# Another order of work in the scan's input stage, late divisions by the inverse root, and earlier output products in one normalisation

## What was changed

Three parts. In `scan_inputs` the list of tiles, the list of takes and the programs of ScalarE and VectorE get another order; the operations stay the same. The late divisions are done as a root on ScalarE (inverse root, then its square) and a refinement of three operations on VectorE, where there were a reciprocal and a product. In the normalisation ahead of the cross attention, TensorE makes the output products of chunk 2 before the means of chunks 0 and 1, and those of chunk 3 ahead of the variances of 0 and 1; VectorE and ScalarE follow in pairs of chunks. Other normalisations keep their order.

```diff
# norm, TensorE
+            else:
+                assert arriving == (2, 3)
+                arrive(2)
+                means(0)
+                means(1)
+                arrive(3)
+                variances(0)
+                variances(1)
+                means_of_arrived(2)
+                means_of_arrived(3)
+                variances(2)
+                variances(3)
...
# norm, VectorE
+                centre_chunk(0)
+                centre_chunk(1)
+                arrives.add(dve, 2)
+                finish(0)
+                arrives.add(dve, 3)
+                finish(1)
+                centre_arrived(2)
+                centre_arrived(3)
+                finish(2)
+                finish(3)
...
# norm, ScalarE
+            if arrives and len(arriving) < NCH:
+                for pair in ((0, 1), (2, 3)):
+                    for c in pair:
+                        square(c)
+                    for c in pair:
+                        root(c)
...
# project
-                if pending and name == "dve" and n == min(own, banks):
-                    pending.normalise(eng)
+                if pending and n == min(own, banks):
+                    (pending.normalise if name == "dve" else pending.invert)(eng)
...
# scan_inputs, tiles of TensorE
-    order = [(kind, h, m) for kind, h, tiles in (("xm", 0, CI), ("xm", 1, CI), ("out", 0, C if earlier else 0),
-                                                 ("out", 1, C if earlier else 0), ("z", 0, CI), ("low", 0, 1),
-                                                 ("delta", 0, CI), ("C", 0, 1), ("low", 1, 1),
-                                                 ("delta", 1, CI), ("C", 1, 1), ("B", 0, 1), ("B", 1, 1),
-                                                 ("z", 1, CI), ("du", 0, QT), ("du", 1, QT)) for m in range(tiles)]
+    OUT = C if earlier else 0
+    order = [(kind, h, m) for kind, h, tiles in (
+        ("xm", 0, range(CI)), ("xm", 1, range(CI - 1)), ("low", 0, range(1)), ("xm", 1, range(CI - 1, CI)),
+        ("delta", 0, range(CI)), ("out", 0, range(OUT)), ("low", 1, range(1)), ("C", 0, range(1)),
+        ("delta", 1, range(CI)), ("out", 1, range(OUT)), ("z", 0, range(CI)), ("C", 1, range(1)), ("B", 0, range(1)),
+        ("B", 1, range(1)), ("du", 0, range(QT)), ("z", 1, range(CI)), ("du", 1, range(QT))) for m in tiles]
...
# scan_inputs, ScalarE
-            take_xm(0)
-            take_xm(1)
-            silu_u(0)
+            for m in range(CI):
+                take_xm(0, m)
+            take_xm(1, 0)
+            silu_u(0, 0)
+            silu_u(0, 1)
+            take_xm(1, 1)
+            silu_u(0, 2)
+            take_xm(1, 2)
+            silu_u(0, 3)
+            take_low(0)
+            take_xm(1, 3)
+            magnitude_of(0, 0)
+            magnitude_of(0, 1)
+            silu_u(1, 0)
+            silu_u(1, 1)
+            magnitude_of(0, 2)
+            magnitude_of(0, 3)
+            positive_of(0, 0)
+            positive_of(0, 1)
+            silu_u(1, 2)
+            silu_u(1, 3)
+            exponential(0)
+            squares(0, (0, 1))
+            take_low(1)
+            squares(0, (2,))
+            positive_of(0, 2)
+            positive_of(0, 3)
+            squares(0, (3,))
+            for m in range(CI):
+                magnitude_of(1, m)
+            exponential(1)
+            squares(1, (0, 1))
+            for m in range(CI):
+                positive_of(1, m)
+            squares(1, (2, 3))
             take_z(0)
-            take_low(0)
-            magnitude_of(0)
-            silu_u(1)
-            exponential(0)
-            squares(0, range(ROOM))
-            positive_of(0)
-            take_low(1)
-            magnitude_of(1)
-            squares(0, range(ROOM, PAIRS))
-            exponential(1)
-            positive_of(1)
             take_b(0)
             take_b(1)
-            squares(1, range(PAIRS))
+            take_du()
             take_z(1)
             first_products()
...
# scan_inputs, VectorE
-            convolve(0)
-            for h in range(CPB if earlier else 0):
-                for m in range(C):
...
+            convolve(0)
             convolve(1)
-            for h in range(CPB):
-                take(("C", h, 0), whole[:, h * W:(h + 1) * W], rows=DS)
-                softplus(dve, h)
+            add_out(0)
+            log_factors(dve, 0, (0, 1))
+            take_c(0)
+            log_factors(dve, 0, (2, 3))
+            log_sum(dve, 0)
+            add_out(1)
+            times_u(dve, 0)
+            log_factors(dve, 1, range(PAIRS))
+            take_c(1)
+            log_sum(dve, 1)
+            times_u(dve, 1)
...
# attention, late pairs (4 in the cross attention, 1 in each batch of the causal one)
+    def invert_late(act):
+        for n, pair in enumerate(late):
+            wait_fetched(act, pair)
+            act.activation(root[:, n, :], recip[:, pair % SLOTS, :], ACT.Abs_reciprocal_sqrt).then_inc(inverted.sem, 1)
+            act.wait_ge(inverted.sem, inverted.at(2 * n + 1))
+            act.activation(root[:, n, :], root[:, n, :], ACT.Square).then_inc(inverted.sem, 1)
+
     def normalise_late(dve):
-        for pair in late:
-            normalise(dve, pair)
+        for n, pair in enumerate(late):
+            e, qc, c = places[pair]
+            x, total, inverse = jobs[e].q[:, c, qc * W:(qc + 1) * W], recip[:, pair % SLOTS, :], root[:, n, :]
+            wait_fetched(dve, pair)
+            dve.wait_ge(inverted.sem, inverted.at(2 * n + 2))
+            dve.tensor_tensor(total, total, inverse, ALU.mult).then_inc(refined.sem, 1)
+            dve.wait_ge(refined.sem, refined.at(2 * n + 1))
+            dve.scalar_tensor_tensor(inverse, total, 2.0, inverse, ALU.subtract, ALU.mult).then_inc(refined.sem, 1)
+            dve.wait_ge(refined.sem, refined.at(2 * n + 2))
+            dve.scalar_tensor_tensor(x, x, -1.0, inverse, ALU.mult, ALU.mult).then_inc(attended.sem, 2)
```

More of the change, by code:

```diff
@@ L152, in variances, with arrive, means_of_arrived @@
                 mm.then_inc(var_ready.sem, 1)
-            for c in range(NCH + 1):
-                if c in arriving:
-                    arrives.turn(pe, c)
+            def arrive(c):
+                arrives.turn(pe, c)
+            def means_of_arrived(c):
+                pe.wait_ge(arrives.added.sem, arrives.added.at((arriving.index(c) + 1) * C))
+                means(c)
+            if not arrives:
+                for c in range(NCH + 1):
+                    if centre and c < NCH:
+                        means(c)
                     if c:
                         variances(c - 1)
[L159 to L163, removed]
+            elif len(arriving) == NCH:
+                for c in range(NCH):
+                    arrive(c)
+                    if c:
+                        variances(c - 1)
+                    means_of_arrived(c)
+                variances(NCH - 1)
+            else:
[10 more added lines that the diff above has]
+                variances(3)
             if tiles and loads:
@@ L214, in finish, with centre_arrived @@
                     scale(c)
-            for c in range(NCH + 2):
-                comes = c in arriving
-                if comes:
+            def centre_arrived(c):
+                dve.wait_ge(arrives.added.sem, arrives.added.at((arriving.index(c) + 1) * C))
+                centre_chunk(c)
+            if not arrives:
+                for c in range(NCH + 2):
+                    if centre and c < NCH:
+                        centre_chunk(c)
+                    if c >= 2:
+                        finish(c - 2)
+            elif len(arriving) == NCH:
+                for c in range(NCH):
                     arrives.add(dve, c)
@@ L221, in _ @@
                         finish(c - 2)
[L222 to L226, removed]
+                    centre_arrived(c)
+                finish(NCH - 2)
+                finish(NCH - 1)
+            else:
+                centre_chunk(0)
[8 more added lines that the diff above has]
+                finish(3)
             take_tiles(dve, "dve", k, tiles, beside)
@@ L255, in _ @@
             act.activation(first[:], k.eps[:, 0:1], ACT.Abs_reciprocal_sqrt).then_inc(root_ready.sem, 1)
[L256 to L260, removed]
+            if arrives and len(arriving) < NCH:
[4 more added lines that the diff above has]
+                        root(c)
+            else:
+                for c in range(NCH + 1):
+                    if c < NCH:
+                        square(c)
+                    if c:
+                        root(c - 1)
             if affine:
@@ L566, with __init__ @@
 class Pending:
-    def __init__(self, fetch, normalise, tiles, needs, attended, pairs, fetches):
+    def __init__(self, fetch, invert, normalise, late, tiles, needs, attended, pairs, fetches):
+        self.invert, self.late = invert, late
         self.fetch, self.normalise, self.tiles, self.needs = fetch, normalise, tiles, needs
@@ L649, in project @@
```

(75 more changed lines are left out.)

## The program it belongs to

```python
# selective scan: everything up to du and B is the "input stage"
xn = _rmsnorm(x, norm_w)
xz = xn @ W_in.T
xm, z = jnp.split(xz, 2, axis=-1)
xc = conv(xm)                      # 4 taps per channel
u = silu(xc + conv_b)
x_dbl = u @ W_x.T
dt, Bm, Cm = jnp.split(x_dbl, [DT_RANK, DT_RANK + D_STATE], axis=-1)
delta = jax.nn.softplus(dt @ W_dt.T + b_dt)
y = _selective_scan(u, delta, A, Bm, Cm, Dp)
out = (y * silu(z)) @ W_out.T + x
...
# attention: the division of the softmax is done on the weighted sums
scores = jnp.einsum('bhqd,bhkd->bhqk', Q, K) / jnp.sqrt(jnp.float32(D_K))
attn = jax.nn.softmax(scores, axis=-1)
out = jnp.einsum('bhqk,bhkd->bhqd', attn, V)
```

## Baseline

| | us |
|---|---|
| median of 3 runs (lowest, highest) | 2842.25 (2841.03, 2847.45) |
| the profiled execution's own time | 2842.65 |
| its span in the profile | 2840.8 |
| TensorE matmul busy | 2329.6 (82%) |
| VectorE busy | 1953.2 (69%) |
| ScalarE busy | 1793.1 (63%) |
| GpSimd busy | 1306.9 (46%) |
| mean granted TensorE clock | 0.937 of full speed |

### Profiler output for the unedited kernel

One profiled execution on the slowest core, in us unless ns is written; L12 is line 12 of the kernel. 1 busy time (PEld: TensorE's weight loads), 2 busy tenths in 40 slices (PEclk: granted clock), 3 DMA queues, 4 the chain that ended last, 5 costly groups with the idle time before them and its releaser, 6 DMA issues. The chain is left out here.

```text
span 2840.8 us, 38443 instructions
## 1 busy us (share of the span) xinstructions
PE 2329.6 (82%) x12354; PEld 1180.7 (42%) x12355; DVE 1953.2 (69%) x1792; ACT 1793.1 (63%) x2794; POOL 1306.9 (46%) x492
## 2 busy tenths in 40 slices
PE   7588888888786888888888766778869679978999
PEld 2244444444334444444443513223322455546444
DVE  7699999999858999999995466933751322216530
ACT  5799999999758999999994234045127311113441
POOL 2099998999804999989994011000000120020000
PEclk8799999999998999999999687889989799999999
DMA  2320001000105000110000040011001510020000
GB/s 91 110 54 30 26 26 42 26 26 27 53 32 132 26 26 30 34 34 26 26 26 18 9 141 3 1 31 31 1 9 42 226 41 23 22 86 2 10 1 30
DMA packets 61703, 115.63 MB, mean 41 GB/s; under 512 B 13587, under 2 KB 21907, under 8 KB 60576
## 3 DMA queue, kind: packets, MB, share of 16 engines
q1 hardware_dynamic: 52992, 103.20, 11.4%
q0 software_dynamic: 8608, 11.05, 1.4%
HBM read 86.39 MB, written 27.53 MB: 40 GB/s over the span
## 5 line engine op out<-in xcount | busy, mean ns | idle before, releaser
L1362 POOL TENSOR_TENSOR hs<-hs,c_bc 128x2048 f32<-128x2048 f32 x256 | 1166.1, 4555 | 64.6 <-DVE hs L1413 49.4
L1413 DVE TENSOR_TENSOR_SCAN hs<-decays,ps 128x512 f32<-128x512 f32 x512 | 610.7, 1215 | 26.3 <-ACT decays L1376 9.7
L1413 DVE TENSOR_TENSOR_SCAN hs<-decays,carry,ps 128x512 f32<-128x512 f32 x512 | 621.6, 1269 | 9.3 <-PE ps L1440 8.3
L1448 PE MATMUL ps<-hs,sel 128*64 128x512 f32 x2048 | 497.6, 607 | 15.0 <-POOL hs L1362 14.7
L1440 PE MATMUL ps<-ident,dbu_even 128*128 128x128 f32 x2048 | 295.1, 283 | 94.3 <-DVE hs L1413 65.6
L1440 PE MATMUL ps<-ident,dbu_odd 128*128 128x128 f32 x2048 | 294.8, 283 | 91.9 <-DVE hs L1413 61.6
L1376 ACT ACTIVATE decays<-delta_far,A 128x512 f32<-128x512 f32 x512 | 358.8, 714 | 10.9 <-DVE hs L1413 10.8
L1376 ACT ACTIVATE decays<-delta_near,A 128x512 f32<-128x512 f32 x512 | 361.8, 719 | 3.1 <-DVE hs L1413 3.1
L1384 ACT ACTIVATE dbu_odd<-du_turned,b_turned 128x512 f32<-128x512 f32 x512 | 359.9, 716 | 0.0
L1384 ACT ACTIVATE dbu_even<-du_turned,b_turned 128x512 f32<-128x512 f32 x496 | 349.0, 716 | 0.0
L1440 PEld LDWEIGHTS ps<-ident,dbu_odd 128*128 128x128 f32 x2048 | 220.9, 142 | 241.8 <-DVE hs L1413 188.5
(11 more groups left out here) (301 smaller groups left out, 2587.9 us busy)
## 6 DMA issues: line engine op xcount, KB each, us to landing
c_bc<-c_rows SPq DMA_DIRECT2D x256, 128.0 KB, 2.8
o_rows<-osb SPq DMA_DIRECT2D x32, 256.0 KB
u_rows<-u SPq DMA_DIRECT2D x4, 1024.0 KB, 4.3
d_rows<-delta SPq DMA_DIRECT2D x4, 1024.0 KB, 4.0
delta_near<-d_rows SPq DMA_DIRECT2D x4, 1024.0 KB, 9.8
hs<-u_rows SPq DMA_DIRECT2D x4, 1024.0 KB, 7.1
delta_far<-d_rows SPq DMA_DIRECT2D x4, 1024.0 KB, 13.0
w_down<-in_expert_proj SPq DMA_DIRECT2D x1, 4096.0 KB, 35.0
```

What stands on the lines that cost most here:

```text
L1362: pool.tensor_tensor(x, x, spread(c_bc[:, g, :], 4), ALU.mult).then_inc(weighed.sem, 1)
L1413: dve.tensor_tensor_scan(hs[:, quad % RING, n, :], decays[:, s % RING, :], ps[:, DBU + s % RING, :], carry[:, at(i * GB, g), blk] if q els ...
L1448: mm = pe.matmul(ps[lo:lo + DB, ACC + quad % 2 * 2 + j // 2, :], k.sel2[:, :], hs[:, quad % RING, j, :], start=False, stop=False, skip_gro ...
```

## On the chip

The kernel now needs 1.6% less time.

The kernel after takes 2796.69 us (median of 4 runs, 2796.02 to 2798.31) against 2844.28 us before (4 runs, 2841.03 to 2847.45): ratio 0.9839, 95% interval 0.9827 to 0.9851, 47.6 us less. The profiled executions have spans of 2840.8 and 2794.4 us, 46.4 us apart.

| stretch (us) | before | after | difference |
|---|---|---|---|
| ahead of the scan inputs | 47.7 | 47.3 | -0.4 |
| scan inputs, batch 0 | 85.9 | 70.5 | -15.4 |
| scan, batch 0 (unchanged code) | 647.5 | 645.9 | -1.6 |
| scan inputs, batch 1 | 97.8 | 72.9 | -24.9 |
| scan, batch 1, to its last step (unchanged code) | 632.4 | 632.9 | +0.5 |

The account below looks back on a forecast made before the run. No engine was taken as full in the scan's input stage; VectorE's longest chain waits on work queued too late. Terms 23 + 12 - 3 + 5 + 4 = 41 us gave 2801 us, between 2787 and 2818.

Parts of the forecast that it names:

- The main cause, waits of VectorE in the scan's input stage: Scan input stages: VectorE stands still for work queued too late; new order gains 23 us in batch 1, 12 in batch 0.
- 18 us of waiting in batch 0: Scan input stage, batch 0: VectorE stands still about 18 us, against about 29 in batch 1, having no output products.
- 12 us of gain: Scan input stage, batch 0: the new order takes 12 us off.
- The remaining wait: Scan input stage: VectorE still waits about 6 us from convolution's end through SiLU, table load, exponential and first square.
- all four waits for output products at 2.75 us: Scan input stage, batch 1: VectorE's 2.75 us wait for the last output product stands for four adds, estimated alike.
- 23 us: Scan input stage, batch 1: the new order takes 23 us off, before 3 us given back to TensorE.
- TensorE takes 3 us back in batch 1: Scan input stage, batch 1: TensorE limits the gain, with few pauses left and z products of 7.03 us per half; 3 us lost.
- The late divisions, 5 us: Cross attention: three operations of about 0.69 us replace two, ScalarE ahead; some 11 us instead of 16, 5 us gained.
- The causal attention, forecast at nothing: The two causal places have one division each, so no gain.
- Output products ahead in the cross normalisation, 4 us: Cross normalisation: last chunk's squares hold TensorE 2.47 us; output products ahead gain 4 us with what is lost further up.
- The way to the other side: Bank releases stall TensorE, its clock falls, z and other products take twice as long: 2857 us; chance of slower 0.03.

## Afterwards

### Why the prediction was right, and where three terms of it missed

The forecast was 2801 us, 41 us less, in a range of 2787 to 2818; measured were 2796.69 us, 47.6 us less. Its main cause held: the new order ends most of VectorE's waits in the scan's input stages for work that other engines had queued too late, and this gave 40.3 us. But its terms were off in opposite directions: the input stages were taken for 32 us, 3 us of loss to TensorE included, and the normalisation was taken for 4 us and brought none. That these misses cancel in part is luck.

**The main cause, waits of VectorE in the scan's input stage: right.** The two stages fell from 85.9 and 97.8 us to 70.5 and 72.9 us, while VectorE's busy time in them stayed the same within 0.8 us; its idle time fell by 14.9 and 24.1 us. With the new order of this stage alone, all else as before, the stages took 71.9 and 72.8 us and the kernel 2799.16 us. Putting back one piece of the old order at a time showed which wait each ends. With the output products of batch 0 back between the two convolutions, batch 1's stage grew by 13.5 us: four waits of VectorE for them are back, 3.62, 2.74, 2.74 and 2.75 us. With the second half's low product taken later and the fourth square of the first half behind the second half's magnitudes, the stages grew by 6.7 and 3.1 us; VectorE then waits 5.79 us in batch 0 for a square that could have been made, as its operand was ready and its buffer free, because ScalarE works in its own order and is waiting for TensorE. With z ahead of the low product and ScalarE's operations ahead of the exponential grouped as before, the first of the polynomial's four factors waits 13.43 us in batch 0 instead of 6.04, and the stages grow by 10.1 and 8.0 us. So each of the three orders ends a wait; how the gain divides among them these runs do not show exactly, as some 3 us of what z cost are a wait that the kernel before did not have.

The Trainium skill, page "TensorE: Matmul & The Clock Gate", in the specifications at its head, has ScalarE's and VectorE's queues as strict first-in first-out, while TensorE may pull weight loads ahead. By that rule a ready square behind a waiting magnitude must wait; the trace agrees (5.79 us).

**The size of it: too small, most of all in batch 0.** The forecast took 18 us of waiting in batch 0 from batch 1's rows, and 12 us of gain; the gain was 15.4 us. In batch 0 two of the three waits had been longer, 20.5 us in all, as its own timeline before the change shows:

```profile
81.82 0.68 DVE L1171 COPY c_whole<-ps 64x512 f32<-64x512 f32 x1 [7.52 <-PE ps L1062]
86.66 2.29 DVE L1014 SCALAR_TENSOR_TENSOR sp_poly<-sp_square,du_turned 128x2048 f32<-128x2048 f32 x1 [4.16 <-ACT sp_square L1116]
...
102.54 2.29 DVE L1014 SCALAR_TENSOR_TENSOR sp_poly<-sp_square,sp_poly 128x2048 f32<-128x2048 f32 x1 [8.80 <-ACT sp_square L1116]
```

The remaining wait was sized rightly: about 6 us forecast, 6.04 measured. In batch 1 two additions are done in it, and 2.36 and 2.41 us of waiting are left. There the forecast took all four waits for output products at 2.75 us; the first was longer:

```profile
800.17 0.69 DVE L1180 TENSOR_TENSOR X<-X,ps 128x512 f32<-128x512 f32 x1 [4.29 <-PE ps L1043]
```

So 23 us was short as well: VectorE's idle time fell by 24.1 us.

**TensorE takes 3 us back in batch 1: wrong, nothing was taken.** TensorE did become nearly full there, 69.0 us busy in 72.9. But VectorE did not pay for it: from the end of its convolutions to the first of the four factors there were 6.05 us (790.26 to 796.31), as in batch 0, where TensorE has no output products (6.04). Nor is the gain TensorE's. The same products took it 3.5 us less than before (4.3 us less in batch 0), at a granted clock of 0.97 instead of 0.88 (0.98 instead of 0.82 in batch 0). But in the run with the old order in the normalisation, whose input stage is that of the kernel after, TensorE was busy in batch 0 for 60.63 us at a granted clock of 0.90, as long as before the change (60.69), and the stage took 70.8 us, 0.3 more than with the faster TensorE. And with the fourth square behind the magnitudes the clock stood at 0.98 in batch 1, and the stage was 3.1 us longer all the same.

**The late divisions, 5 us: about right in their stretch.** From the first product of the projection behind the cross attention to the next normalisation it was 21.1 us and is 16.7; 22.5 us in a run with the old divisions, 17.1 to 18.1 us in three other runs with the new ones. VectorE needs three operations of 0.69 us a pair where a reciprocal of 3.34 us and a product of 0.69 stood. The whole time does not show this gain: with the new order of the input stage alone, and the old divisions, the kernel took 2799.16 us, 2.5 more than the kernel after, in runs that lie 12 us apart. The causal attention, forecast at nothing, and all behind it changed by 0.6 us.

**Output products ahead in the cross normalisation, 4 us: wrong.** The stretch took 63.3 us before, 63.8 after, and 63.4 us with the old order put back into the kernel after. The forecast read one wait of TensorE, 2.47 us ahead of the last chunk, and assumed that as much was lost further up. Nothing was: from its first product to the first query product TensorE was busy for 30.8 of 33.3 us before, and for 31.0 of 33.8 us after, now with waits of 0.73 and 2.02 us for the last two chunks. So at most 2.5 us of waiting could be ended there, and the new order has waits of as much. Nor did it matter what comes first after the pause of 4.1 us ahead of this stage. TensorE began at the lower of its two clock levels (1.2 GHz) either way, with a granted clock of 0.54 in the first 6.6 us before and of 0.70 in the first 10.0 us after, and lost some 3 us by it. Before, the means of chunks 0 and 1 came first and took 6.67 us, against 3.60 us at the higher level (2.4 GHz) in the kernel after:

```profile
1523.29 6.67 PE L144 MATMUL ps<-X,inv 128*128 128x512 f32 x8 [4.13 <-PEq L663]
```

```profile
1491.31 3.60 PE L144 MATMUL ps<-X,inv 128*128 128x512 f32 x8
```

After, the 16 matmuls of the first output products came first and took 10.04 us, against 7.03 us for the same work at the higher level.

**The way to the other side did not come.** The forecast named stalls by bank releases that would halve TensorE's clock and lead to 2857 us. In batch 1 TensorE waits only once, 0.45 us, between the xm products and the end of the stage. In batch 0 it waits six times, some 12 us in all, and twice for a bank that ScalarE has still to empty:

```profile
95.77 3.65 PE L1124 MATMUL ps<-u,dbu_odd 128*64 128x512 f32 x8 [3.06 <-ACT delta L1133]
...
103.20 1.64 PE L1118 MATMUL ps<-ident,u 128*128 128x128 f32 x12 [2.32 <-ACT zs L1133]
```

In this execution the clock stayed up (0.98). In the run with the old order in the normalisation the same wait of 3.06 us was followed by eight matmuls in 6.67 us instead of 3.65, at a granted clock of 0.53, and the stage still took 70.8 us: stalls and clock did come, but off the longest chain.

The input stages and the divisions give 40.3 + 4.4 = 44.7 us of the 46.4 us between the two spans. The rest is no larger than what unchanged code does by itself: the scan of batch 0 took 647.5, 645.9, 642.8, 642.7, 643.2, 642.9 and 645.7 us in the seven profiled executions. Why is not known.

### What to carry to other kernels

In a stage with no full engine, list what the engine of the longest chain waits for, and ask of each wait whether its operand was late or only queued late on an engine that works in its own order; here the second kind gave 40 us without one instruction less. A wait stands for a gain only where the engine that waits is not already busy for nearly all of the stretch: add up its idle time in the whole stretch first, as 30.8 of 33.3 us busy would have shown that 4 us were not there. A faster or fuller TensorE on the same stretch proves nothing by itself; here a run with TensorE as slow as before kept the gain. A term read from one instance (batch 1) is not a term of the other (batch 0): read both.

### What the runs showed of the hardware

A VectorE reciprocal over 128 x 512 took 3.34 us, 4.8 times a product of the same size (0.69 us). The inverse root and its square on ScalarE (0.63 us each) with three VectorE operations take 2.13 us of VectorE a pair, once the chain is filled.

The change of the activation table ahead of the exponential took 1.31 us from the end of SiLU to the start of the exponential, in batch 0 of the kernel after:

```profile
73.68 0.72 ACT L1160 ACTIVATE u<-u,mamba_vec 128x512 f32<-128x512 f32 x1 [0.84 <-DVE u L1246]
74.42 1.28 ACT L1165 ACT_TABLE_LOAD   x1
75.71 1.91 ACT L1165 ACTIVATE du_turned<-du_turned 128x2048 f32<-128x2048 f32 x1
```

The Trainium skill, page "ScalarE: Activation LUTs", section "What ACT_TABLE_LOAD costs", has about 1283 ns for the load, which this trace shows, and a drain of about 1380 ns with it, 2.66 us in all for a switch; no such second part shows here, and the measurement decides: 1.31 us of the 6.04 us wait.
